# Square-block turns on VectorE in place of TensorE's transposes, in a fused attention and feed-forward kernel

### Which function is being tuned?

```python
def layernorm(x): return (x - mean(x)) / sqrt(var(x) + 1e-5)          # over the 256 features

def attn(n, qk, ov):                                                  # n: 8 x 512 x 256
    s = einsum('bsd,de,bte->bst', n, qk, n) / 16                      # causal mask, softmax
    return einsum('bst,btd,de->bse', softmax(mask(s)), n, ov)

def ffn(n):                                                           # hidden width 1024, weights in {-1, 0, 1}
    h = silu(n @ w1.T * s1) * (n @ w2.T * s2)
    h = gelu(h @ h1.T * sh1)
    h = gelu(h @ h2.T * sh2)
    return h @ w3.T * s3

x = x + layernorm(attn(layernorm(x), qk, ov))
x = x + layernorm(ffn(layernorm(x)))
```

### What does the change do?

The transposes of `x` and `mid` for chunks 1 to 7 leave TensorE. VectorE turns the normed rows in blocks of 32 by 32: for each of the four groups of 32 token rows, four instructions write the blocks of one group of 32 features to the partitions of those features, in a buffer `turned` that lies over `y_tok`. The sixteen instructions per input are put in two halves between the hidden pairs. The high and low halves are then made from `turned` in SBUF instead of from PSUM. x is loaded a second time, straight into `n_tok`, where it is normed in place; the load into `x_tok` stays. The order of VectorE's statistics and normalisation is the same in all chunks now. The last layer keeps the last hidden piece of its first two token tiles for later, as the last chunk did before.

```diff
+    turned = place("turned", DT * S, over=y_at)[0]
...
+            def load_n(a):
+                sp.dma_start(n_tok[:, :].rearrange("p (j d) -> p j d", j=TT),
+                             x_in[a, :, :].rearrange("(j p) d -> p j d", p=P)).then_inc(n_loaded, 16)
...
+            sp.wait_ge(fT0_psum, 2)
+            load_n(1)
...
-            store(sp, 0)
             with sp.Fori(1, CHUNKS - 1) as i:
+                sp.wait_ge(turned_set["mid"], i)
+                load_n(i + 1)
+                store(sp, i - 1)
                 load_x(i + 1)
-                store(sp, i)
+            store(sp, CHUNKS - 2)
...
                 for k in range(DT):
-                    high(col(xT_hi, k), side[k][:, :], xT_psum, DT * a + k + 1, xT_hi_set)
+                    high(col(xT_hi, k), col(turned, k), turned_set["x"], a, xT_hi_set)
...
                 for k in range(DT):
-                    high(col(fT_hi, k), side[k][:, :], fT_psum, DT * f + k + 1, fT_hi_set)
+                    high(col(fT_hi, k), col(turned, k), turned_set["mid"], a, fT_hi_set)
...
             def norm_x_stats(a):
-                dve.wait_ge(x_loaded, 16 * a)
+                dve.wait_ge(n_loaded, 16 * a)
                 for h in range(2):
-                    norm_stats("x", a, h, x_tile)
+                    norm_stats("x", a, h, n_tile)
...
+            def turn(n, a, *quarters):
+                dve.wait_ge(normed[n], TT * a + TT)
+                if quarters[0] == 0:
+                    dve.wait_ge(out_stored, 16 * a)
+                for b in quarters:
+                    rows = n_tok[32 * b:32 * b + 32, :].rearrange("p (t k c m) -> p t k c m",
+                                                                  t=TT, k=DT, c=4)
+                    for c in range(4):
+                        cols = turned[32 * c:32 * c + 32, :].rearrange("p (k t b m) -> p t k b m",
+                                                                       k=DT, t=TT, b=4)
+                        last = dve.transpose(cols[:, :, :, b, :], rows[:, :, :, c, :])
+                if quarters[-1] == 3:
+                    last.then_inc(turned_set[n], 1)
...
-                if not early:
-                    norm_x_stats(a)
+                norm_x_stats(a)
+                h(1, 0)
+                norm_x_apply(a)
+                turn("x", a, 0, 1)
+                h(1, 1)
+                turn("x", a, 2, 3)
                 h(1, 2)
-                if not early:
-                    norm_x_apply(a)
                 h(1, 3)
                 for k in range(DT):
-                    low(col(xT_lo, k), side[k][:, :], col(xT_hi, k), xT_hi_set,
+                    low(col(xT_lo, k), col(turned, k), col(xT_hi, k), xT_hi_set,
                         DT * f + k + 1, xT_lo_set)
...
                 shifts(a)
-                h(2, 6, 7)
+                turn("mid", a, 0, 1)
+                h(2, 6)
+                turn("mid", a, 2, 3)
+                h(2, 7)
...
+                dve.wait_ge(fT_lo_set, DT * f + DT)
                 read_out(f, 0, 1)
...
+            def last_layers(f, full):
+                for some in (range(HT - 1), range(HT - 1, HT)):
+                    for j in (0, 1):
+                        last_layer(f, j, full, some)
+                for j in (2, 3):
+                    last_layer(f, j, full)
...
-                transposes(a, "x", xT_psum)
...
-                transposes(a, "mid", fT_psum)
-                for j in range(TT):
-                    last_layer(f, j, full)
+                pe.wait_ge(x_updated, TT * a + TT)
+                last_layers(f, full)
```

More of the change, by code:

```diff
@@ L178, in sandwich_kernel @@
         x_loaded, out_stored = sem("x_loaded"), sem("out_stored")
+        n_loaded, turned_set = sem("n_loaded"), {n: sem(f"{n}_turned") for n in ("x", "mid")}
         dense_loaded, scales_loaded = sem("dense_loaded"), sem("scales_loaded")
@@ L203, in sandwich_kernel @@
         x_updated, resid_kept = sem("x_updated"), sem("resid_kept")
-        fT_psum, fT_hi_set, fT_lo_set = sem("fT_psum"), sem("fT_hi_set"), sem("fT_lo_set")
+        fT_hi_set, fT_lo_set = sem("fT_hi_set"), sem("fT_lo_set")
         gate_psum, lin_psum, gate_read, lin_read = (
@@ L655, in norm_x_apply @@
                 for h in range(2):
-                    norm_apply("x", a, h, n_tile, x_tile)
+                    norm_apply("x", a, h, n_tile, n_tile)
+            def turn(n, a, *quarters):
[11 more added lines that the diff above has]
+                    last.then_inc(turned_set[n], 1)
             def first_gated(f, o):
@@ L735, in add_att @@
                 dve.wait_ge(rstd_set["att"], 2 * a + h + 1)
+                if h == 0 and not (isinstance(a, int) and a == 0):
+                    dve.wait_ge(x_loaded, 16 * a)
                 for j in (2 * h, 2 * h + 1):
@@ L854, in h @@
                         hidden(f, layer, o)
-                early = isinstance(f, int) and f == 0
-                if early:
-                    norm_x_stats(a)
-                if early:
-                    h(1, 0)
-                    norm_x_apply(a)
-                    h(1, 1)
-                else:
-                    h(1, 0, 1)
                 if a is None:
-                    h(1, *range(2, HT))
+                    h(1, *range(HT))
                     h(2, *range(HT))
@@ L914, in body @@
                 shifts(a)
-                h(2, 6, 7)
+                turn("mid", a, 0, 1)
+                h(2, 6)
+                turn("mid", a, 2, 3)
+                h(2, 7)
                 for k in range(DT):
-                    low(col(fT_lo, k), side[k][:, :], col(fT_hi, k), fT_hi_set,
+                    low(col(fT_lo, k), col(turned, k), col(fT_hi, k), fT_hi_set,
                         DT * f + k + 1, fT_lo_set)
+                dve.wait_ge(fT_lo_set, DT * f + DT)
                 read_out(f, 0, 1)
@@ L962, in keep_clock_up @@
                     pe.matmul(main[3][:, 0:P], ident[:, :], ident[:, :])
[L964 to L974, removed]
             def pair(hi, lo, first, cols):
```

### What did one profiled run look like?

The page is one execution under the profiler, slowest core; times in us unless marked ns, Lnnn a source line. Parts: engine busy times, 40 slices in busy tenths (PEclk is TensorE's granted clock), DMA queues, the critical chain, the costliest instruction groups (busy, mean ns, idle before and its releaser), DMA issues.

```text
span 792.1 us, 10947 instructions
## 1 busy us (share of the span) xinstructions
PE 782.1 (99%) x4110; PEld 670.6 (85%) x4110; DVE 457.2 (58%) x1155; ACT 323.4 (41%) x504; POOL 110.8 (14%) x134
## 2 busy tenths in 40 slices
PE   8999999999999999999999999999999999999996
PEld 7888888888888888888888888888888888888886
DVE  4895376744666446764467535575465753656335
ACT  5673614435243442435325253252622536134120
POOL 4735010200111001200012001020010200102001
PEclk9999999999999999999999999999999999999999
DMA  9700000100001000010000000010000100000000
GB/s 346 300 27 1 0 1 1 54 2 0 1 1 53 0 0 0 0 53 0 0 0 26 26 0 0 0 53 0 0 0 0 53 0 0 0 0 27 0 1 29
DMA packets 10678, 20.90 MB, mean 26 GB/s; under 512 B 672, under 2 KB 8992, under 8 KB 9248
## 3 DMA queue, kind: packets, MB, share of 16 engines
q1 hardware_dynamic: 9808, 19.79, 6.8%
q10 hardware_dynamic: 848, 0.80, 0.3%
HBM read 16.40 MB, written 4.19 MB: 26 GB/s over the span
## 4 chain that ended last, share of the span: by engine, by line
PE 97%; DVE 2%; DMA 0%; issue 0%; ACT 0%; POOL 0%; POOLq 0%; DVEq 0%
PE main L1072 59%; PE main L1041 13%; PE side L950 4%; PE side L1089 4%; PE side L949 4%; PE side L948 4%; PE main L1089 3%; PE side L970 2%; PE main L1259 1%; PE side L1014 1%; PE side L1259 1%; PE side L1181 0%; DMA x_tok<-in_x 0%; PE side L1216 0%; PE side L1189 0%
## 5 line engine op out<-in xcount | busy, mean ns | idle before, releaser
L1072 PE MATMUL main<-hid_hi,w 128*128 128x512 f32 x1024 | 400.8, 391 | 0.0
L1072 PE MATMUL main<-hid_lo,w 128*128 128x512 f32 x1024 | 399.2, 390 | 0.0
L1072 PEld LDWEIGHTS main<-hid_lo,w 128*128 128x128 f32 x1024 | 192.4, 188 | 38.7
L1072 PEld LDWEIGHTS main<-hid_hi,w 128*128 128x128 f32 x1024 | 192.4, 188 | 38.6
L442 ACT ACTIVATE hid_new<-main,scales 128x512 f32<-128x512 f32 x128 | 88.1, 689 | 324.2 <-PE main L1072 323.8
L691 DVE CAST hid_hi<-hid_new 128x512 fp32r<-128x512 f32 x128 | 55.9, 437 | 247.6 <-ACT hid_new L442 247.1
L602 DVE TENSOR_TENSOR hid_lo<-hid_new,hid_hi 128x512 fp32r<-128x512 f32 x128 | 90.2, 705 | 4.4
L1041 PE MATMUL main<-fT_lo,w 128*128 128x512 f32 x224 | 87.2, 389 | 0.0
L1041 PE MATMUL main<-fT_hi,w 128*128 128x512 f32 x224 | 87.2, 389 | 0.0
L417 ACT ACTIVATE gated<-main,scales 128x512 f32<-128x512 f32 x56 | 38.6, 690 | 78.3 <-PE main L1041 78.3
L329 POOL TENSOR_TENSOR att_rstd<-att_var_eps,neg_half 128x2 f32<-128x2 f32 x16 | 11.0, 688 | 321.3 <-DVE att_var_eps L724 321.3
(11 more groups left out here) (155 smaller groups left out, 1049.1 us busy)
## 6 DMA issues: line engine op xcount, KB each, us to landing
w_raw<-in_h SPq DMA_DIRECT2D x8, 1024.0 KB, 19.0
x_tok<-in_x SPq DMA_DIRECT2D x7, 512.0 KB, 3.9
out<-y_tok SPq DMA_DIRECT2D x7, 512.0 KB, 2.9
w_raw<-in_w SPq DMA_DIRECT2D x3, 1024.0 KB, 9.9
x_tok<-in_x ACTq DMA_DIRECT2D x1, 256.0 KB, 3.9
x_tok<-in_x SPq DMA_DIRECT2D x1, 256.0 KB, 3.6
dense_raw<-in_ov SPq DMA_DIRECT2D x1, 256.0 KB, 4.1
dense_raw<-in_qk ACTq DMA_DIRECT2D x1, 256.0 KB, 4.8
```

What stands on the lines that cost most here:

```text
L1072: last = pe.matmul(main[o % 4][:, :], w_tile(f"h{n}", k, o * P, P), x, start=start, stop=stop)
```

### How long did it take before?

| | |
|---|---|
| median of 3 runs | 793.47 us (793.35 to 793.66) |
| profiled execution, its span | 793.89 us, 792.1 us |
| TensorE (PE) busy | 782.1 us, 99% of the span |
| VectorE (DVE) busy | 457.2 us, 58% |
| ScalarE (ACT) busy | 323.4 us, 41% |
| GpSimd (POOL) busy | 110.8 us, 14% |
| chain that ended last, by engine | PE 97%, DVE 2% |
| granted TensorE clock | 9 tenths or more in all 40 slices |
| transposes (line 970) | 112, 272 ns each, 14.5 us |
| hidden pair on VectorE: cast (line 691), low half (line 602) | 437 ns, 705 ns |
| load of x, 512 KB, issue to landing | 3.9 us |
| chunk 1: statistics of x on VectorE; first query on TensorE | 52.32 us; 64.98 us |

### What did the forecast say?

TensorE was taken to bound the kernel, busy for 99% of the span. A gross gain of 12.3 us less stalls of 2 and 3 us and perhaps 1 us for drains, about 6.5 us net, gave 787 us, range 781 to 799 us.

### Did it help?

New time over old: 1.0298, so slower.

With the change the kernel takes 817.34 us (816.46 to 818.0, 4 runs) against 793.57 us beside it: a ratio of 1.0298, 95% interval 1.028 to 1.0316. It is slower by 23.8 us.

A forecast was written before the change was run, and what follows sets the result against it.

The forecast's parts named there:

- the price of one block transpose: On VectorE: 0.33 us per block transpose, taken from the normalisation's four 256-element passes in 1.38 us; 5.3 us per input.
- x in six chunks: Ahead of the queries: VectorE's chain ends at about 353.3, TensorE is there at 353.0; 0.3 us stall each, 2 us.
- mid in seven chunks: In the last layer: VectorE's chain ends near 315.0, the last hidden piece is needed at 315.2; this just fits.
- x in chunk 1: Queries of the first overlapped chunk: VectorE's chain ends near 67 against 64.1, a stall of 3 us.
- the forecast's 1 us for drains: A loss of perhaps 1 us for drains, taken off the gross gain; the prediction gives no place for it.
- the two tight places: The queries waiting for x, 0.3 us of stall per chunk in six chunks, and the last layer for mid, just fitting.
- The gross gain: On TensorE: taking out eight transposes frees 0.88 us, fourteen times, 12.3 us.
- The other side: Block transposes of 0.40 us or more delay both chains over 1.1 us per input; about 800 us; chance of slower 0.24.

### Why was the prediction wrong?

The forecast was 787 us, faster than before; the kernel took 817.34 us instead of 793.57. It became slower because VectorE's block transposes ("turns") don't overlap one another: VectorE then ends its work for each input about 2 us behind TensorE (once 5 us), which stalls in fourteen places, ahead of the queries for the attention's input ("x") and in the last layer for the net's input ("mid").

**The step that failed is the price of one block transpose.** It was taken as 0.33 us from the starts of four normalisations of 256 elements that take 1.38 us together. The trace shows 436 ns each and starts 0.449 us apart. The normalisations overlap each other; the block transposes didn't, because each writes another group of 32 partitions than the one before. With the same 224 transposes written to the partitions that they were read from, the starts lay 0.35 us apart on average and the kernel took 794.45 us. In that run a turn that kept the group of the one before started 0.33 us after it, as forecast, and one that changed the group waited until the one before had ended. So the 0.33 us holds for turns that overlap, and the mistake was to count on the overlap. Of the loss of 23.8 us, 22.9 us go away when three of four turns keep their group. The Trainium skill, "VectorE: DVE Perf Modes", section "Two Vector instructions with no wait between them", says that an instruction is held until all earlier ones on VectorE are done when its output starts in another quadrant of 32 partitions than the last output into the same memory did, and likewise for inputs. The trace agrees: turns that changed their group started 13 to 15 ns after the end of the one before, and those that kept it 63 to 70 ns ahead of that end.

**What 0.12 us does sixteen times.** It adds 1.9 us to two chains that were judged to fit with 0.3 us of stall at x and none at mid. With 0.449 us the forecast's own sums give:
- x in six chunks: VectorE ends 2.2 us behind TensorE; the measured stall was 1.92 us, the loss 2.25 us with the restart of the queries.
- mid in seven chunks: VectorE has the last hidden piece at 316.9 us and TensorE wants it at 315.2, 1.7 us earlier; the measured waits were 1.06 and 0.35 us, the loss 1.04 + 0.88 = 1.92 us.
- x in chunk 1: VectorE ends at 68.9 us and TensorE is there at 64.1, 4.8 us earlier; the measured stall was 4.88 us.

With these stalls and the forecast's 1 us for drains it would have been 793.5 - 12.3 + 6 x 2.2 + 7 x 1.7 + 4.8 + 1 = 812 us. So the order of VectorE's work and the two tight places were read rightly, and one price makes most of the error.

**The gross gain was right.** Eight transposes out of TensorE's queue were to free 0.88 us, fourteen times, 12.3 us. With one transpose over 128 partitions in place of four, which leaves out the move of the blocks to other partitions and leaves VectorE ahead in every chunk, the kernel took 781.44 us beside 793.97, and each of the fourteen places gained 0.87 to 0.89 us. The length of one transpose on record, 272 ns, is no guide to that: eight of them hold the queue for 0.11 us each. The Trainium skill, "TensorE: Matmul & The Clock Gate", "Part 4: PE-mode transpose", has about 275 ns for one of 128 by 128 in a kernel, measured with bf16. The length on record here, for float32, is near it.

**The clock was left out.** Behind the stall of chunk 1 the queries ran 0.43 us apart instead of 0.23, at a granted clock of 0.50 (70 to 74 us), which is 1.2 GHz; the same happened once more in a later chunk (0.50 from 271 to 272.4 us). The parts of the loss beyond stall and gain are 6.95 + 0.88 - 4.88 = 2.95 us in chunk 1, with the restart of the queries, and 3.85 - 2.25 = 1.6 us in the later one. The account is 6 x 2.25 + 7 x 1.92 + 4.9 + 4.5 - 12.3 = 24.0 us. This is most of what lies between the 812 us above and the measured 817.

**The other side was named, and held too cheap.** The prediction gave "0.40 us or more" for a block transpose as what would turn it, at about 800 us, and a chance of 0.24 that the kernel is slower. With 0.449 us, and the clock on top, it became 817. A price that no row showed, in chains with nothing to spare (0.3 us late at x, 0.2 us early at mid), called for a wider range.

### What carries over to other kernels?

Price a run of small VectorE instructions by the distance of their starts, from a row with the same partition pattern, not from a row with the same element count; the turns and copies here that changed their group of 32 partitions each time didn't overlap. When work moves off a full engine, add it to the in-order chain of the engine that takes it, up to the point where the full engine waits: here 0.449 instead of 0.35 us, 16 times per input, decided between 817.3 and 794.5 us. VectorE idle for 42% of the span said nothing about room inside a chain of 15 us.

### What did the runs show that was not expected?

- The number of partitions hardly counts for a block transpose: where it didn't have to wait, one of 128 partitions by 256 elements lasted about 402 ns and one of 32 by 256 about 393 ns. Sixteen narrow ones that waited for each other took 7.2 us for what four wide ones turn in 1.5 us, though those leave the blocks on their partitions.
- A plain copy with the same change of partitions lasts 285 ns and starts 0.30 us after the last, 13 to 14 ns after its end. So the copies are held as well; they cost less because they are shorter.
- A stall of 1.92 to 1.95 us ahead of the queries was followed by 1.2 GHz in some chunks and by 2.4 GHz in others of equal order. With both inputs on VectorE one of six later chunks lost 1.6 us to it, with x alone five of six; so taking away all stalls at mid brought 1.8 us and not 7.3. With the turns kept on their partitions a stall of 3.4 us in chunk 1 was followed by the full clock (1.00 from 66 to 72 us). What decides it was not found.
